# Four layers on one core: the attention weight split in layer M, the expert blocks by token half, banks and transposes at the layer ends

## What was changed

- The high part of `mix` goes to `a_hi`, over the rows xn and rb, and its rest to `a_lo`, over `mix` itself. Both are made in the first pair of M's first block; `mix_hi` and `mix_lo` become `lat_hi` and `lat_lo`, for the expert weight alone.
- The expert blocks run as eight groups (`quad`): four tiles for the first token half, then the same four for the second, each group in bank `i % 4`. Their up weights 2 and 3 use the other half of the weight buffers and are split at the end of F; 4 to 7 are split within the first expert block.
- `out_banks` is (3, 4, 5) for A and (4, 5, 7) for the first expert block. The latter's evacuations are written out instead of looped.
- At the ends of M and F the pairs 0 and 1 are turned after the token tiles 5 and 6 instead of 4 and 6, and the rests of pair 1 are evacuated inside the norm of pair 2.
- The last projection of the scan goes to bank 4, between the gate half and the up half of M's first group, and the last transposes into the second group.

```diff
@@ -66,6 +66,10 @@
         self.out_banks = (4, 5, 3) if self.seven else (4, 5, 6, 7) if self.opening else (4, 5)
+        if attention:
+            self.out_banks = (3, 4, 5)
+        elif layer == "E" and not final:
+            self.out_banks = (4, 5, 7)
     def splits(self):
...
@@ -150,6 +154,17 @@
+def mats_of(layer, tile):
...
+    return slice(tile // 2 % 2, tile // 2 % 2 + 1) if layer == "E" else slice(0, 2)
...
+def part_of(layer, tile):
...
+    m = mats_of(layer, tile)
+    return slice(m.start * KD * P, m.stop * KD * P)
...
 def heir(layer, tile):
...
@@ -199,10 +215,13 @@
     raw.append(place("raw3", [2 * KD * P])[0])
+    xn_at = here[0]
     xn = [place(f"xn{u}", [D])[0] for u in range(2)]
...
     rb = [place(f"rb{u}", [D])[0] for u in range(2)]
+    a_hi, _ = place("a_hi", [KD, D], F32R, at=xn_at)
     ln1_at = here[0]
+    assert ln1_at == xn_at + KD * D * 4
     ln1, _ = place("ln1", [D])
...
@@ -608,11 +625,11 @@
-            def mix_rest(i):
...
-                pool.wait_ge(S["mixhl_hi"], i + 1)
-                for k in (2 * i, 2 * i + 1):
-                    ins = pool.tensor_tensor(mix_lo[:, k, :], mix[:, k, :], mix_hi[:, k, :].bitcast(F32), ALU.subtract)
+            def mix_rest():
...
+                pool.wait_ge(S["mixhl_hi"], 1)
+                for k in range(KD):
+                    ins = pool.tensor_tensor(a_lo[:, k, :], mix[:, k, :], a_hi[:, k, :].bitcast(F32), ALU.subtract)
                 ins.then_inc(S["mixhl_lo"], 1)
...
@@ -628,11 +645,19 @@
                         prepare(*own)
-                for p in range(b.straight // 2):
-                    if p == 1 and b.opening:
+                if b.layer == "E":
+                    for i in range(4):
+                        split_lo(b, i)
+                        if not b.final:
+                            lo_up("E", 4 + i)
+                    if not b.final:
+                        continue
+                for p in range(b.straight // 2 if b.gated else 0):
+                    if p == 0 and b.pending is not None and b.pending.layer == "SSD":
+                        mix_rest()
+                    if p == 1:
                         prepare(b.layer, 4)
                         prepare(b.layer, 5)
-                    if p == 1:
                         for i in range(2):
...
@@ -646,14 +671,14 @@
                         if b.layer == "F":
-                            for i in range(2):
-                                mix_rest(i)
+                            for tile in (2, 3):
+                                lo_up("E", tile)
                     else:
...
                 elif not b.attention:
-                    for i in range(2, 4):
+                    for i in range(2, 4) if b.opening else ():
                         split_lo(b, i)
...
@@ -896,20 +922,23 @@
             def pair(b, p, following, pending=None, last_pair=False):
                 g = b.group0 + 4 * p
-                normed = pending is not None and pending.layer != "SSD"
+                ssd = pending is not None and pending.layer == "SSD"
                 activate(b, g, 0)
-                if normed:
+                if ssd:
+                    for i in (NT - 4, NT - 3):
+                        evac_hi(NT + i, i, 6 + i % 2)
+                elif pending is not None:
                     scales(pending, NT // 2 - 1)
...
                         normalize(pending, NT // 2 - 1, u)
-                if pending is not None and not normed:
-                    for i in (NT - 4, NT - 3):
-                        evac_hi(NT + i, i, 6 + i % 2)
                 activate(b, g + 1, 1)
...
                 hi_down(b, p)
+                if ssd:
+                    act.wait_ge(S["x_added"], NT)
+                    copy(a_hi[:, :, :], mix[:, :, :], "mixhl_hi")
                 if b.opening and p == 1:
...
@@ -927,6 +956,35 @@
                     hi_sums(*following[1])
...
+            def quad(b, pending):
...
+                for i in range(8):
+                    activate(b, b.group0 + i, i % 2)
+                    if i == 0 and pending is not None:
+                        scales(pending, NT // 2 - 1)
+                        for u in range(2):
+                            normalize(pending, NT // 2 - 1, u)
+                    if i == 2 and pending is not None:
+                        for u in range(2):
+                            evac_hi(pending.norm0 + NT - 2 + u, NT - 2 + u, 6 + u)
+                    if i == 3:
+                        hi_down(b, 0)
+                    if i in (4, 5):
+                        split_hi(b, i - 4)
+                        if pending is not None:
+                            hi_up("E", i)
+                    if i == 5:
+                        hi_down(b, 1)
+                        if pending is not None:
+                            for half in range(2):
+                                act.wait_ge(S["gateT_mm"], half + 1)
+                                copy(xn[half][0:8, :], bank[4 + half][0:8, :], "gateT_done")
+                            copy(lat_hi[:, :, :], lat[:, :, :], "mixhl_hi")
+                for i in (2, 3):
+                    split_hi(b, i)
+                    if pending is not None:
+                        hi_up("E", 4 + i)
             def unit(b, u):
...
@@ -1004,18 +1058,16 @@
                     hi_sums(*own)
-                    if b.layer == "F" and b.final:
-                        for i in range(2):
-                            at = slice(2 * i, 2 * i + 2)
-                            copy(mix_hi[:, at, :], mix[:, at, :], "mixhl_hi")
                     if b.final:
...
                             down_pair(b, q + 1, (b, q))
+                            if b.layer == "F" and q == 0:
+                                for tile in (2, 3):
+                                    hi_up("E", tile)
                     continue
-                if not b.attention:
+                if b.opening:
                     for i in range(2, 4):
                         split_hi(b, i)
-                if b.opening:
                     sum_hi(b, 4)
...
@@ -1316,9 +1368,9 @@
-            def split_mix(src):
-                wait(dve, "mixhl_hi", 3)
-                dve.tensor_tensor(mix_lo[:, :, :], src[:, :, :], mix_hi[:, :, :].bitcast(F32),
+            def split_lat():
+                dve.wait_ge(S["mixhl_hi"], 2)
+                dve.tensor_tensor(lat_lo[:, :, :], lat[:, :, :], lat_hi[:, :, :].bitcast(F32),
                                   ALU.subtract).then_inc(S["mixhl_lo"], 1)
             def evac_pending(pending):
...
@@ -1368,18 +1420,14 @@
             def pair(b, p, pending=None):
                 g = b.group0 + 4 * p
-                late = b.mats == 1 or pending is not None and pending.layer == "SSD"
                 if b.opening and p == 1:
...
                     x_third(b)
-                if late:
-                    product(b, g + 1, 1, 2 * p + 1, 0)
                 if pending is not None:
                     evac_pending(pending)
-                if not late:
-                    product(b, g + 1, 1, 2 * p + 1, 0)
+                product(b, g + 1, 1, 2 * p + 1, 0)
                 if b.opening and p == 1:
...
@@ -1388,6 +1436,19 @@
                 product(b, g + 3, 1, 2 * p + 1, 1)
...
+            def quad(b, pending):
...
+                for i in range(8):
+                    product(b, b.group0 + i, i % 2, i % 4, i // 4)
+                    if i == 2 and pending is not None:
+                        evac_pending(pending)
+                    if i == 3:
+                        lo_down(b, 0)
+                    if i == 6:
+                        lo_down(b, 1)
+                        if pending is not None:
+                            split_lat()
             def unit(b, u):
...
@@ -1453,11 +1514,21 @@
                 wait(dve, "xn_done", b.norm0 + 2 * p)
-                finish_norm(2, shifted=True)
-                if before is not None:
+                inside = b.seven and p == 2
...
+                def rests(u):
...
                     a, q = before
+                    evac_lo(a.norm0 + 2 * q + u, 2 * q + u, 6 + u)
...
+                def between(k):
...
+                    if inside and k in (5, 7):
+                        rests((k - 5) // 2)
+                finish_norm(2, shifted=True, between=between)
+                if before is not None and not inside:
                     for u in range(2):
-                        evac_lo(a.norm0 + 2 * q + u, 2 * q + u, 6 + u)
+                        rests(u)
             def down_out(b, p, first=False, used=None):
...
@@ -1711,9 +1781,12 @@
             def project(c):
                 pe.wait_ge(S["ylo_done"], c + 1)
-                wait(pe, "ht_done", c)
+                if c < NT - 1:
+                    wait(pe, "ht_done", c)
+                else:
+                    pe.wait_ge(S["state_done"], NT - 1)
                 for k in range(KD):
```

(113 more changed lines are left out.)

## The program it belongs to

```python
# layer 0 attention: a Mamba-2 scan and a gated layer ("M", 1792 inner features)
h = x + mamba2(rmsnorm(x, ln1_w), w_in, conv_w, conv_b, A_log, D, dt_bias, w_out)
a0 = h + silu(h2 @ gate_w.T) * (h2 @ up_w.T) @ down_w.T       # h2 = rmsnorm(h, ln2_w)
x = layernorm(x + a0)
# layer 0 ffn: a gated layer ("F", 1376 inner features)
x = layernorm(x + (silu(x @ W_gate.T) * (x @ W_up.T)) @ W_down.T)
# layer 1 attention ("A"): every batch entry is a sequence of one token
x = layernorm(x + attention(x, weight_qkv, weight_proj))
# layer 1 ffn ("E", 1024 inner features): top-2 sum of the logits scales one product
shared = relu(x @ up_w) ** 2 @ down_w
routed = (((x @ fc1_w) @ expert_w) * top2_sum(x @ gate_w)) @ fc2_w
x = layernorm(x + layernorm(shared + routed, ln_gamma, ln_beta))
```

## The kernel as it stood

| what | before |
|---|---|
| median of 3 runs | 758.39 us (756.83 to 760.37) |
| the profiled execution | 756.89 us |
| its span, first to last instruction | 755.2 us |
| mean granted TensorE clock | 0.988 |
| TensorE busy | 710.5 us, 94% |
| VectorE busy | 439.9 us, 58% |
| GpSimd busy | 337.4 us, 45% |
| ScalarE busy | 298.6 us, 40% |
| first wait of TensorE for its first data | 11.4 us |

### One profiled run, no edit

The page is one execution under the profiler, slowest core; times in us unless marked ns, Lnnn a source line. Parts: engine busy times, 40 slices in busy tenths (PEclk is TensorE's granted clock), DMA queues, the critical chain, the costliest instruction groups (busy, mean ns, idle before and its releaser), DMA issues.

```text
span 755.2 us, 8743 instructions
## 1 busy us (share of the span) xinstructions
PE 710.5 (94%) x3130; PEld 558.3 (74%) x3130; DVE 439.9 (58%) x831; ACT 298.6 (40%) x504; POOL 337.4 (45%) x275
## 2 busy tenths in 40 slices
PE   3899999999999999999998999999997999999992
PEld 1577844777788888888887888888886886787881
DVE  4755543699579444343449399443447993643576
ACT  2323425764233362443543433352544445405112
POOL 2110043885178758474670186677446001603411
PEclk9999999999999999999999999999999999999997
DMA  8599101000010121110210010130110001100002
GB/s 280 211 270 228 58 1 57 28 1 1 28 56 29 56 72 34 62 57 29 84 56 29 28 56 29 56 99 29 28 56 29 0 1 57 56 1 29 0 29 83
DMA packets 15689, 45.16 MB, mean 60 GB/s; under 512 B 2080, under 2 KB 2080, under 8 KB 14624
## 3 DMA queue, kind: packets, MB, share of 16 engines
q1 hardware_dynamic: 14784, 38.32, 15.0%
q0 software_dynamic: 864, 6.29, 4.0%
HBM read 42.51 MB, written 2.10 MB: 59 GB/s over the span
## 4 chain that ended last, share of the span: by engine, by line
PE 83%; DVE 10%; issue 3%; ACT 1%; DMA 1%; POOL 0%; SPq 0%; ACTq 0%; DVEq 0%
PE bank L1547 24%; PE bank L1549 24%; PE bank L1548 24%; PE bank L1651 4%; DVE xT_lo L1112 2%; DMA lat_fc<-in_fc 1%; DVE xres L1449 1%; PE bank L1591 1%; DVE rest L1336 1%; PE bank L1568 1%; PE bank L1599 1%; PE bank L1676 1%; PE bank L1702 1%; PE bank L1700 1%; DVE stat L1074 1%
## 5 line engine op out<-in xcount | busy, mean ns | idle before, releaser
L470 POOL TENSOR_TENSOR up_lo<-raw,up_hi 128x1024 fp32r<-128x1024 f32 (+1 forms) x35 | 77.9, 2229 | 255.0 <-ACT up_hi L671 255.0
L1547 PE MATMUL bank<-xT_hi,up_hi 128*128 128x512 f32 x374 | 148.2, 396 | 6.4 <-DVE xT_lo L1112 6.2
L1549 PE MATMUL bank<-xT_hi,up_lo 128*128 128x512 f32 x374 | 146.4, 391 | 0.0
L1548 PE MATMUL bank<-xT_lo,up_hi 128*128 128x512 f32 x374 | 146.2, 391 | 0.0
L590 POOL TENSOR_TENSOR h_lo<-hT,h_hi 128x1024 fp32r<-128x1024 f32 (+3 forms) x46 | 86.9, 1916 | 43.0 <-ACT h_hi L671 43.0
L1547 PE MATMUL bank<-wd_hi,h_hi 128*128 128x512 f32 x264 | 103.9, 394 | 1.4 <-issue 0.8
L1548 PE MATMUL bank<-wd_lo,h_hi 128*128 128x512 f32 x264 | 103.0, 390 | 0.0
L1549 PE MATMUL bank<-wd_hi,h_lo 128*128 128x512 f32 x264 | 102.9, 390 | 0.0
L1547 PEld LDWEIGHTS bank<-xT_hi,up_hi 128*128 128x128 f32 x374 | 70.6, 189 | 24.3 <-DVE xT_lo L1112 6.0
L1549 PEld LDWEIGHTS bank<-xT_hi,up_lo 128*128 128x128 f32 x374 | 70.5, 188 | 15.0
L1548 PEld LDWEIGHTS bank<-xT_lo,up_hi 128*128 128x128 f32 x374 | 70.7, 189 | 14.5 <-issue 0.2
(11 more groups left out here) (214 smaller groups left out, 1377.6 us busy)
## 6 DMA issues: line engine op xcount, KB each, us to landing
raw<-in_up_M SPq DMA_DIRECT2D x14, 512.0 KB, 3.3
wps<-in_wp POOLq DMA_DIRECT2D x6, 1024.0 KB, 11.3
raw<-in_up_F SPq DMA_DIRECT2D x11, 512.0 KB, 3.2
raw<-in_down_M SPq DMA_DIRECT2D x6, 512.0 KB, 3.5
raw<-in_w_in SPq DMA_DIRECT2D x5, 512.0 KB, 7.0
raw<-in_down_F SPq DMA_DIRECT2D x5, 512.0 KB, 3.6
xres<-in_x SPq DMA_DIRECT2D x4, 512.0 KB, 7.5
wps<-in_wp SPq DMA_DIRECT2D x1, 2048.0 KB, 10.3
```

Source lines behind the costliest of these rows:

```text
L470: pool.tensor_tensor(dst, src, hi.bitcast(F32), ALU.subtract).then_inc(S[f"w_lo{slot}"], 1)
L1547: pe.matmul(out, s_hi, m_hi, start=first, stop=False, skip_group_check=onto)
L1548: pe.matmul(out, s_hi, m_lo, start=False, stop=False, skip_group_check=onto)
L1549: return pe.matmul(out, s_lo, m_hi, start=False, stop=last, skip_group_check=onto)
```

## Forecast, written ahead of the run

The prediction took TensorE to bound the kernel, leaving only its layer-end waits to gain. Its terms summed to -9.3 us, less 1.0 for collisions -8.3, so 758.4 us became 750 us, range 745.5 to 755.5.

## On the chip

The edit saved 1.6% of the run time.

| what | before | changed |
|---|---|---|
| median | 757.89 us (4 runs, 756.83 to 760.37) | 746.19 us (4 runs, 744.2 to 747.74) |
| ratio | 1 | 0.984, 95% interval 0.9803 to 0.9876 |
| the profiled execution | 756.89 us | 747.12 us |
| its span | 755.2 us | 745.4 us |
| mean granted TensorE clock | 0.988 | 0.988 |

The change saves 11.7 us by the medians and 9.8 us by the two spans. TensorE's busy time fell by only 1.6 us, so most of the gain is time in which it stood.

A forecast was written before the change was run, and what follows sets the result against it.

The forecast's parts named there:

- TensorE bounds the kernel: Wherever the change acts: TensorE is busy 94% of the span, so only its layer-end waits, together 11.4 us, can be gained.
- the end of F: End of layer F: moving the attention split off VectorE's short norm steps and later transposes take 3.0 of 4.1 us.
- The two small expert splits: End of F: two smaller GpSimd splits of expert weights move in, so only 3.0 of the 4.1 us wait is counted.
- the end of M: End of layer M: VectorE's own chain hardly gets shorter, so 1.0 of 1.9 us of waits goes.
- the start of M: Scan into layer M: last projection ahead of the first up half starts normalization earlier; 1.5 of 2.3 us goes.
- the expert blocks: Expert blocks: token-half order gives evacuation slack and an early first-half split, -1.6 and -1.5 us; two short waits perhaps 0.7.
- fresh collisions of GpSimd and VectorE: No place named: 1.0 us taken off the summed gain for new collisions of the two engines.
- The forecast's way to a slower kernel: First pairs of M: moved split holds VectorE 4.2 us, later transposes cost 3, giving 766 us; slower by over 0.5%: 0.07.

## Looking back

### Why the prediction was right in its sum, and where its terms missed

The main cause of the measured gain is that the split of the attention weight left the end of layer F. There its four GpSimd operations had held four short steps of VectorE's norm at 1.2 us each instead of 0.18, so that TensorE stood 4.1 us for a normalized tile and then worked at a lower granted clock (0.64 over 4 us). With the split put back there alone the changed kernel took 751.5 us instead of 746.2, with a wait of 3.9 us; with the split moved alone the kernel before took 752.6 us instead of 757.1. That is 4.5 to 5.3 us, about half of the gain. The later turns and evacuations at the layer ends gave 2.2 to 3.6 us, and only with the split gone: with them alone put back the changed kernel took 749.8 us, and with the split at its old place they gave 0.3 us. The start of M gave 2.0 us and the expert blocks 1.8.

- The forecast said that TensorE bounds the kernel and that the change can give nothing but TensorE's waits. In the main it held: the spans differ by 9.8 us, its busy time by 1.6. But slow matmuls count as busy, and they are part of the account: 1.4 us of them left the end of F and 1.7 us came into the experts.
- The forecast was 750 us, from a gain of 8.3; measured were 746.2, a gain of 11.7 by the medians, near the lower end of the range of 745.5 to 755.5. By the two traces it is 9.8; the stretch ahead of every change alone varied between 183.4 and 186.9 us in the six profiled kernels, so 1 or 2 us of the medians have no place in the trace.
- At the end of F the forecast counted 3.0 us off a wait of 4.1, since GpSimd's split would no longer lengthen VectorE's short steps: the mechanism was right, and the term was half the size of what came, 6.0. The row of the wait is not the whole price of a stop: the slow matmuls behind it cost 1.4 us, and they are no idle time, so no list of waits has them; another wait of 0.4 us went too. The two small expert splits that moved in, for which the forecast kept 1.1 us, cost nothing in the place where they came to lie. With the turns and the evacuations put back alone, the same two splits fell on short norm steps (1.15 and 1.22 us), and the stretch from there through the attention layer took 2.2 us more.
- At the end of M the forecast counted 1.0 us off waits of 1.9: it gave 0.3. The turn comes a tile later, but VectorE is held 2.0 us by the rest of an up weight there as before, and TensorE now waits 0.8 us for the bank that VectorE empties late, in place of the 1.1 us for the normalized tile.
- At the start of M it counted 1.5 us off waits of 2.3, since the last projection of the scan moves ahead: the stretch became 2.0 us shorter. The waits fell to 0.6 us, by 1.7; the rest fits the slow first matmul after a stop, 0.47 to 0.50 us in the chain against 0.23.
- In the expert blocks it counted 3.8 us, from three waits or groups of waits that the order by token half should end: this step failed. All the old waits went, but the new order put a new one in: ScalarE makes five copies in a row behind the activation of the sixth group, its next activation comes late, and VectorE makes the down weight's rest, which was ready to be made, only behind the product that waits for this activation. TensorE stood 2.1 us and lost 1.7 us more by the clock (0.57 over 4 us), so the experts gave 1.8 us. With that rest made one product earlier the kernel took 742.0 us, no wait was left there, and the experts gave 5.6 us (113.3 to 107.8): the old waits, too, were worth more than the 3.8 us counted.
- The forecast kept 1.0 us for fresh collisions of GpSimd and VectorE. None is seen to cost TensorE anything in the changed kernel: with the split moved alone, M's first stretch took 51.26 us as before. The forecast's way to a slower kernel, 766 us, rested on the same collision in M; VectorE stood waiting for TensorE there (4.8 us beside the split), so it cost nothing.
- That the sum came out within 2 us of the trace is in part luck: the end of F was taken 3.0 us too small, the start of M 0.5 and the reserve 1.0, while the experts were taken 2.0 us too large and the end of M 0.7.

Not tried: the last projection of the scan in its old place. That it makes the 2.0 us at the start of M is argued from the waits, and from the fact that M's first stretch is the same with and without the split in it (49.25 and 49.23 us, 51.26 and 51.26 us). The order by token half was not tried alone either, nor the turns without the evacuations.

### What to carry to other kernels

Before counting a background split on GpSimd as free, look at what VectorE does beside it: here a chain of tiny steps paid a whole GpSimd operation per step (1.2 us instead of 0.18), while sums out of a bank and statistics paid nothing (0.68 and 0.69 us). And look along VectorE's chain for the place where a delay comes out: 2.0 us lost at the end of F reached TensorE 30 us later. Do not price a stop of TensorE by its length alone: read the granted clock of the microseconds behind it, which here added 1.4 to 3.0 us to stops of 2.1 to 4.1 us. When groups are reordered, walk the in-order queues of the helper engines too: an operation whose data are ready can stand behind one whose data are not.

### What the runs showed of the hardware

- Stops of TensorE of 2.1, 3.9 and 4.1 us were each followed by a granted clock below 1 (means of 0.57, 0.69 and 0.64 over 4 us), and matmuls 0.43 us apart instead of 0.23. The stop of 1.5 us ahead of the first attention matmul, with the split moved alone, was not. The price did not grow with the stop: 1.7 us of work behind 2.1 and 3.9 us, 1.4 behind 4.1, where the low clock began within the stop.
- Nor is it fixed for one stop. The same stop of 2.1 us in the experts was followed by a low clock about twice as long in the profiled execution of the kernel with the turns and evacuations put back. There the expert stretch took 112.83 us instead of 111.56, with the matmuls 0.43 us apart from 647 to 652 us, some 3.0 us lost instead of 1.7:

```profile
646.00:650.00 4.00, 3.57 (x8) 2.81 (x9) 3.94 (x12) 0.79 (x1) 0.00 (x0) 0.50 0.56 193
650.00:655.00 5.00, 5.00 (x18) 4.02 (x17) 1.92 (x2) 2.36 (x4) 4.66 (x3) 0.75 0.15 57
```
